# Two GpSimd operands moved to addresses of phase 8 modulo 16 bytes

**Trace summary.** One profiled execution on the slowest core, in us unless ns is written; L12 is line 12 of the kernel. 1 busy time (PEld: TensorE's weight loads), 2 busy tenths in 40 slices (PEclk: granted clock), 3 DMA queues, 4 the chain that ended last, 5 costly groups with the idle time before them and its releaser, 6 DMA issues. The chain is left out here.

```text
span 3280.9 us, 100131 instructions
## 1 busy us (share of the span) xinstructions
PE 3152.2 (96%) x40420; PEld 2138.7 (65%) x40420; DVE 2878.7 (88%) x4973; ACT 2666.5 (81%) x4560; POOL 2681.8 (82%) x1365
## 2 busy tenths in 40 slices
PE   5999999999999999998997899999999999999998
PEld 3666666666666666665564566666666666666665
DVE  7989989988989989995777999999999989999995
ACT  4888888888888888883686788888888888888884
POOL 7989989989989989991003999999999999999992
PEclk9999999999999999999898999999999999999999
DMA  3100000010010000001000000010010010000000
GB/s 86 56 21 21 26 29 13 26 33 9 27 35 8 26 23 7 6 7 50 1 2 35 6 7 6 7 39 7 6 39 6 6 39 6 15 30 7 6 7 15
DMA packets 61598, 65.64 MB, mean 20 GB/s; under 512 B 17622, under 2 KB 54614, under 8 KB 57814
## 3 DMA queue, kind: packets, MB, share of 16 engines
q1 hardware_dynamic: 61142, 59.25, 5.9%
HBM read 37.20 MB, written 9.44 MB: 14 GB/s over the span
## 5 line engine op out<-in xcount | busy, mean ns | idle before, releaser
L486 POOL TENSOR_TENSOR arena<-arena 128x1024 f32<-128x1024 f32 x384 | 908.8, 2367 | 30.1
L477 POOL TENSOR_TENSOR arena<-arena 128x1024 f32<-128x1024 f32 x384 | 906.3, 2360 | 25.9 <-ACT arena L857 11.1
L493 POOL TENSOR_TENSOR arena<-arena 128x1024 f32<-128x1024 f32 x384 | 723.3, 1905 | 190.8 <-DVE arena L603 190.8
L1129 PE MATMUL ps_a<-w_qk,stream 128*128 128x512 f32 x1536 | 752.5, 613 | 16.4 <-DVE arena L613 13.4
L1144 PE MATMUL ps_h<-arena,w_vo 128*128 128x256 f32 x3072 | 727.2, 380 | 3.4 <-DVE arena L603 3.2
L1144 PEld LDWEIGHTS ps_h<-arena,w_vo 128*128 128x128 f32 x3072 | 561.1, 190 | 75.5 <-DVE arena L603 4.5
L857 ACT ACTIVATE arena<-ps_a 128x512 f32<-128x512 f32 x768 | 418.9, 601 | 179.5 <-PE ps_a L1129 174.9
L613 DVE TENSOR_TENSOR arena<-ps_a,arena 128x1024 f32<-128x1024 f32 x384 | 467.0, 1216 | 59.9 <-ACT arena L857 59.8
L619 DVE TENSOR_REDUCE arena<-arena 128x16 f32<-128x1024 f32 x384 | 462.9, 1205 | 12.9 <-ACT arena L863 10.0
L1122 PE MATMUL ps_t<-ident,arena 128*128 128x128 f32 x3072 | 402.3, 274 | 19.8 <-POOL arena L493 3.3
L863 ACT ACTIVATE arena<-arena 128x1024 f32<-128x1024 f32 x384 | 414.3, 1079 | 8.3
(11 more groups left out here) (165 smaller groups left out, 5127.3 us busy)
## 6 DMA issues: line engine op xcount, KB each, us to landing
w_qk<-fWqkv SPq DMA_DIRECT2D x12, 1024.0 KB, 5.2
arena<-arena SPq DMA_DIRECT2D x192, 48.0 KB, 1.9
vo_scr<-w_vo SPq DMA_DIRECT2D x6, 1024.0 KB, 4.3
w_vo<-vo_scr SPq DMA_DIRECT2D x6, 1024.0 KB, 7.3
arena<-fWqkv SPq DMA_DIRECT2D x6, 512.0 KB
arena<-fWo SPq DMA_DIRECT2D x6, 512.0 KB
arena<-arena SPq DMA_DIRECT2D x192, 16.0 KB, 1.8
w<-fW SPq DMA_DIRECT2D x12, 192.0 KB, 5.4
```

The lines of the kernel that those rows point to most:

```text
L477: pool.tensor_tensor(swapped.rearrange("p (c d) -> p c d", d=DH), raw[n].rearrange("p (c d) -> p c d", d=DH), tab.unsqueeze(1).to_broadcas ...
L486: pool.tensor_tensor(r, r, swapped, ALU.add).then_inc(add_s, 1)
L493: pool.tensor_tensor(r, r, rn[u % 2][:, n * HEADS:(n + 1) * HEADS].unsqueeze(2) .to_broadcast([P, HEADS, DH]), ALU.mult).then_inc(rot_s, 1)
L1129: last = pe.matmul(A[:, n * 512:(n + 1) * 512], stream[:, c0:c0 + P], w_qk[:, u // TILES % 2, off:off + 512], start=True, stop=True)
```

**Timings so far.**

| | value |
|---|---|
| median of three runs | 3287.95 us |
| the profiled execution | 3282.72 us, span 3280.9 us |
| TensorE busy | 3152.2 us (96%) |
| VectorE busy | 2878.7 us (88%) |
| GpSimd busy | 2681.8 us (82%) |
| ScalarE busy | 2666.5 us (81%) |
| mean granted TensorE clock | 0.989 |

**Computes.**

```python
def attn_layer(x, Wqkv, qs, ksc, Wo):               # 16 heads of 64, window 32
    q, k, v = split_heads(x @ Wqkv)
    q = l2norm(q) * qs
    k = l2norm(k) * ksc
    q = q * cos * scale + rotate_half(q) * sin * scale
    k = k * cos * inv + rotate_half(k) * sin * inv
    return local_attention(q, k, v) @ Wo
...
for i in range(DEPTH):                               # DEPTH = 6
    x = attn_layer(shift_tokens(x), ...) + x
    x = ffn_layer(shift_tokens(x), ...) + x
```

**Change tried.**

`skewed` advances the carving position until it is 2 elements past a multiple of 4, so the buffer begins 8 bytes past a multiple of 16 bytes, counted from the arena's start. `swapped` and the three rope tables are carved so. Behind `swapped` 2 more elements are skipped, which brings the buffers after it back to phase 0 (4 elements further on than before); `raw` and `rot` keep phase 0. The tables are 256 elements each, so the second and third have phase 8 without a gap, and so have the three weight-folding buffers behind them, `f_wv`, `f_wo` and `f_wvt`.

```diff
+        def skewed(n):
+
+            used[0] += (2 - used[0]) % 4
+            return carve(n)
+
...
         square = [carve(INNER) for _ in range(2)]
-        swapped = carve(INNER)
+        swapped = skewed(INNER)
+        used[0] += 2
         rot = [[carve(INNER) for _ in range(2)] for _ in range(2)]
...
-        table = [carve(4 * DH) for _ in range(3)]
+        table = [skewed(4 * DH) for _ in range(3)]
         f_wv, f_wo, f_wvt = carve(INNER), carve(INNER), carve(INNER)
```

**Outcome.** The kernel needs nearly the same time, 0.28% less.

| | before | after |
|---|---|---|
| median of ten runs | 3286.06 us (3283.06 to 3288.93) | 3277.48 us (3274.57 to 3279.38) |
| ratio after to before | | 0.9972, 95% interval 0.9963 to 0.9982 |
| profiled execution, span | 3282.72, 3280.9 us | 3279.38, 3277.6 us |
| GpSimd busy | 2681.8 us | 2403.9 us |
| VectorE busy | 2878.7 us | 2851.1 us |

The kernel is 8.6 us faster by the medians (0.26%); the ratio goes by all runs and not by the medians, and gives 0.28%. Twelve us had been forecast.

What follows compares the result with a forecast made beforehand. TensorE was taken to bound the steady part, with GpSimd running almost without gaps and VectorE nearly as full at the second stack's start. Fills 8 us plus steady part 4 us made 12 of 3288, so 3276 us, range 3250 to 3292.

Steps and rivals of the forecast that it cites:

- 8 from the fills: In the two fills, about 6 steps each, VectorE leaves some 0.7 us per step: 12 x 0.7 = 8 us.
- 4 from the rest: Steady part: TensorE's idle 3.25 us per 400 comes to some 21 us over 2600; a fifth given back, 4 us.
- two inputs in equal phase: GpSimd's swap (L477) and add (L486): reading inputs in equal phase was taken as part of some 0.45 us.
- 0.45 us per operation: Swap and add: if 0.45 us falls away from each of four operations, GpSimd's step is 1.8 us shorter.
- little of it lies on the path: Whole kernel: of the 1.8 us per GpSimd step little lies on the path; 12 us of 3288 in sum.
- The room in the fill: Fills: VectorE, busy 14.12 and 14.70 of 15 us, leaves 0.3 to 0.9 us per step, say 0.7.
- the small gaps: Start of the second stack: GpSimd runs with nothing but the small gaps between its instructions; no size given.
- The other side: Shifted addresses make the four operations 10% slower, 0.47 us x 192 unabsorbed: 3378 us; slower by over 0.2%: chance 0.15.

**Why the prediction was right.**

The main cause of the 8.6 us: GpSimd's swap (it multiplies the raw rows by a table) and its add take 2001 ns instead of 2360 and 2367 because their two inputs no longer begin at the same phase, the start address modulo 16 bytes, and this shortens the fills of the two stacks' pipelines, where GpSimd set the pace. With the new addresses in the first 16 units of each stack alone the kernel took 0.9981 of the time before (0.9972 to 0.9990), some 6.2 of 3286 us (8.0 by the medians), where the whole change takes 0.9972 (0.9963 to 0.9982). The forecast was 12 us less than 3288, 8 from the fills and 4 from the rest. That its 3276 us lies within 1.5 us of the measured 3277.48 is in part luck: ten runs put the kernel before 1.9 us lower than the three it started from, and the gain itself was 8.6 us.

**That two inputs in equal phase cost GpSimd time was assumed, without a row that showed it, and holds.** With all operands at phase 8 both operations were back at 2371 and 2368 ns and the gain was gone (ratio 1.0). With only the tables moved the swap kept 2001 ns and the add returned to 2362 ns. A difference of 4 bytes gave 2005 and 1998 ns.

**Its size was put at 0.45 us per operation and was 0.36.** The prediction took the distance from 2360 to 1905 ns, the time of the product whose second input is one repeated number per head. At the phases tried the second input still costs 0.1 us: 2001 against 1905 ns. GpSimd's step is 1.4 us shorter, not 1.8.

**That little of it lies on the path was right, and for the steady part the reason too.** Of 278 us taken from GpSimd's work 273 came back as its idle time, 256 of them in front of the product that waits for VectorE's norms. In the steady stretch TensorE is busy 397.56 of 400 us after and 396.75 before. The sharpest evidence is a kernel in which GpSimd's swap and add were cut to 64 of 1024 columns: GpSimd was then busy 150.07 of those 400 us, TensorE 397.04, and the kernel took 0.9980 of the time before (0.9970 to 0.9991), so it was no faster than with the change of addresses (0.9972).

**The fills were to give 8 us; the fills alone gave 6.2, in an interval from 3.3 to 9.2.** In the fill of the second stack eight steps took 117.38 us before and 113.49 after; the first two show the full 1.4 us each (14.7 to 13.3 us), after that GpSimd waits for the others again. Its waits in front of the product with the norms from 1780 to 1900 us, before and after:

```profile
POOL arena L493 <- DVE arena L603: 4.6, 8, 0.7
...
POOL arena L499 <- DVE arena L609: 10.4, 8, 2.7
```

The same eight steps took 117.0 to 117.5 us in the three traces with equal phases there and 113.5 to 115.2 us in the three with the inputs of both operations apart. With swap and add cut to 64 columns they took 112.11 us, so only 1.4 us were left to win there. The gain of the first fill isn't shown: its first 15 steps took 230.5 us both before and after, 237.4 and 233.2 in the other two traces with equal phases, 231.5 and 229.9 in the other two with the inputs apart, and 234.9 us with GpSimd's swap and add cut. They scatter by more than the gain, and the kernel with the least work for GpSimd is not among the shortest.

**The room in the fill was put down to VectorE, and that reading of its busy time was wrong.** The prediction saw VectorE busy 14.12 to 14.70 of 15 us in the fill and GpSimd "with nothing but the small gaps". Part of that busy time is VectorE standing still for GpSimd. VectorE computes the norms by a chain of short instructions (L593 to L603). In the timeline of before, three of these instructions in one fill step (start, duration, line):

```profile
1835.40 0.19 DVE L598 TENSOR_TENSOR arena<-ps_h,arena 128x32 f32<-128x32 f32 x1
1835.63 1.94 DVE L599 SCALAR_TENSOR_TENSOR ps_h<-arena 128x32 f32<-128x32 f32 x1
1837.48 0.18 DVE L600 SCALAR_TENSOR_TENSOR arena<-arena 128x32 f32<-128x32 f32 x1
```

and GpSimd at the same time:

```profile
1835.14 2.37 POOL L486 TENSOR_TENSOR arena<-arena 128x1024 f32<-128x1024 f32 x1
1838.16 3.77 POOL L493 TENSOR_TENSOR arena<-arena 128x1024 f32<-128x1024 f32 x2 [0.65 <-DVE arena L603]
```

L599 reads SBUF twice (the same vector as both inputs) and takes 1.94 us where its median is 0.20; it ends at 1837.57, just after GpSimd's add at 1837.51. Only then can the rest of the norms be computed, and GpSimd waits 0.65 us for them. So the "small gap" of 0.65 us is this chain: GpSimd's add holds up VectorE, and GpSimd then waits for what it held up. This is no single case: in the trace before, L599 took over 0.4 us 28 times out of 198, and each time it ended 0.05 to 0.07 us after an add or a swap of GpSimd. The Trainium skill, page "SBUF — State Buffer", section "SBUF: two separate sides", says that a VectorE instruction with two SBUF inputs and a GpSimd instruction that reads SBUF exclude each other for a whole instruction; the rows above agree, 1.94 us against 0.20. After the change L599 (then L605) takes 42.4 us in all instead of 60.6, and L603 (then L609) 38.2 instead of 46.0:

```profile
L599 DVE SCALAR_TENSOR_TENSOR ps_h<-arena 128x32 f32<-128x32 f32 (+2 forms) x198 | 60.6, 306 | 6.8
...
L603 DVE SCALAR_TENSOR_TENSOR arena<-arena 128x32 f32<-128x32 f32 (+2 forms) x198 | 46.0, 232 | 6.7
```

```profile
L605 DVE SCALAR_TENSOR_TENSOR ps_h<-arena 128x32 f32<-128x32 f32 (+2 forms) x198 | 42.4, 214 | 6.7
...
L609 DVE SCALAR_TENSOR_TENSOR arena<-arena 128x32 f32<-128x32 f32 (+2 forms) x198 | 38.2, 193 | 6.8
```

That accounts for 26.0 of the 27.6 us by which VectorE's busy time fell. So the 8 us of the forecast, 0.7 us of room in VectorE for each of 12 steps, came near the measured 6.2 by luck: two steps gained 1.4 us each, twice that room, because GpSimd's operations and not VectorE set their length, and the later ones gained little.

**From the steady part 4 us were expected; what is there is not settled.** With the new addresses outside the first 16 units alone the ratio was 0.9990 (0.9981 to 1.0000), about 3.3 us with an interval that begins at nothing. In the traces of before and after, 78 steady steps of the first stack differ by 0.6 us and 79 of the second by 0.5; but the 78 steps range from 1187.3 to 1194.4 us over all eight traces, so single traces can't settle it. Against a steady gain speaks that the kernel with GpSimd's swap and add cut in every step took 0.9980 of the time before, hardly less than the 0.9981 with the new addresses in the first 16 units alone. Which step a gain of 3 us would come from isn't shown.

**The other side, four operations 10% slower, did not come.** All four got faster, at both differences of phase that were tried.

**What to carry to other kernels.**

Where a GpSimd product or sum of two float32 inputs matters, begin its two inputs at different phases modulo 16 bytes, 4 or 8 bytes apart as tried here; it took 15% off the operation for a few bytes of padding, and with both inputs moved alike it took nothing off. Before counting on it, look which engine is full in that stretch: here 278 us less work on one engine were worth 8.6 us, because TensorE was full in the steady stretches (397 of 400 us) and GpSimd set the pace in the fills alone. And read a long busy time of a short instruction as a possible wait: compare its longest with its median, and look what ended on the other engine at that moment.

**What the runs showed of the hardware that had not been expected.**

GpSimd's time for two full float32 inputs of 128x1024 depends on the difference of their start addresses modulo 16 bytes: 2360 to 2371 ns at 0 (both at phase 0, or both at phase 8), 1998 to 2005 ns at 4 and at 8. (The swap's second input is a row of 64 table values, read anew for each of the 16 heads.) That the period is 16 bytes and not more can be read from the carving: the swap's inputs were 48 bytes apart modulo 64 before and 16 with all operands at phase 8, the add's 0 both times, and all of these were slow. The output's phase made no difference (2001 ns at phase 0 and at phase 8). Why equal phases are slow, and what a difference of 12 does, no run here shows. VectorE's norm instruction L599, with the same SBUF vector as both inputs, took up to 2009 ns before against a median of 203; whenever it took over 0.4 us, its end followed that of a GpSimd operation by 0.05 to 0.07 us, and it was counted as busy all the while.
